# Entry of a layer's attention: second sequence projected with the first, rows in six banks, operands of three sequences moved within SBUF

### What is the reference?

```python
# L, B, S, D, H = 4 layers, 16 sequences of 256 rows, width 128, 16 heads of 8; all float32
def _attn(x, W_qkv, b_qkv, W_ao, b_ao):
    b, s, d = x.shape
    qkv = jnp.einsum('bsd,od->bso', x, W_qkv) + b_qkv
    qkv = qkv.reshape(b, s, 3, H, DH)
    q = jnp.moveaxis(qkv[:, :, 0], 2, 1)
    k = jnp.moveaxis(qkv[:, :, 1], 2, 1)
    v = jnp.moveaxis(qkv[:, :, 2], 2, 1)
    scores = jnp.einsum('bhqd,bhkd->bhqk', q, k) * SCALE
    wts = jax.nn.softmax(scores, axis=-1)
    o = jnp.einsum('bhqk,bhkd->bhqd', wts, v)
    o = jnp.moveaxis(o, 1, 2).reshape(b, s, d)
    return jnp.einsum('bsd,od->bso', o, W_ao) + b_ao

for l in range(L):
    m = _mamba(x, ...)
    x = _ln(x + m, g1[l], be1[l])
    a = _attn(x, W_qkv[l], b_qkv[l], W_ao[l], b_ao[l])
    x = _ln(x + a, g2[l], be2[l])
    h = jax.nn.gelu(jnp.einsum('bsd,fd->bsf', x, W_f1[l]) + b_f1[l], approximate=False)
    x = x + jnp.einsum('bsf,df->bsd', h, W_f2[l]) + b_f2[l]
```

### Which lines change?

The projection of sequence 1 follows that of sequence 0 directly, into bank 6 beside bank 7; that of sequence 2 takes the hook where sequence 1 stood. The rows of sequence 0 and of the first half of sequence 1 go as twelve pairs over six banks, all reduced by VectorE from PSUM (before, two banks for sequence 1, with a ScalarE copy of every fourth row). The operands of sequences 0, 1 and 2 of each layer go straight from `hqks` to `hqk` within SBUF, as sixteen transfers of 48 KB (four head groups `j` by four `g`), with a semaphore for each `j`; the rows wait for a head group and not for the whole. The send of sequence 0's maxima stands behind sequence 1's transfers and ahead of sequence 2's (before, behind all three scatters), and GpSimd splits the maxima ahead of sequence 2's parts. The scratch in DRAM has two halves, used in turn from sequence 3 on.

```diff
--- before.py
+++ after.py
@@ -290,7 +290,7 @@
         mneed = at("mneed", [P, 2], where=w)
 
         ps = ctx.enter_context(nc.psum_tensor("ps", [P, 8, CH], F32))
-        hqk_d = nc.dram_tensor("hqk_scratch", (4, GROUPS, DH, 3, 2, SEQ), F32, kind="Internal").ap()
+        hqk_d = nc.dram_tensor("hqk_scratch", (2, 4, GROUPS, DH, 3, 2, SEQ), F32, kind="Internal").ap()
         slot_d = nc.dram_tensor("slot_scratch", (SLOTS * RANK, ROW), F32, kind="Internal").ap()
         back_d = nc.dram_tensor("back_scratch", (2 * TOK + SPARE * P, D), F32, kind="Internal").ap()
         rank_d = nc.dram_tensor("rank_scratch", (BATCH * HEADS, SEQ), F32, kind="Internal").ap()
@@ -480,6 +480,10 @@
 
             return 2 + 3 * (b % 2)
 
+        def direct(l, b):
+
+            return 192 * l + (64 * b + 80)
+
         def cleared(l):
 
             return l * 2 + 4
@@ -576,18 +580,19 @@
             sp.dma_start(gw[:], gw_d).then_inc(load_g, 16)
 
             def head_attention(l):
-                def spill(b):
+                def spill(b, r):
                     B = l * BATCH + b
                     sp.wait_ge(hd_parts, nth(hd_parts, B))
-                    sp.wait_ge(hd_scat, every(hd_scat, B - 1))
-                    sp.dma_start(hqk_d.rearrange("j g d t a n -> (j g d) (t a n)"),
+                    sp.wait_ge(hd_scat, every(hd_scat, B - 2))
+                    sp.dma_start(hqk_d[r % 2].rearrange("j g d t a n -> (j g d) (t a n)"),
                                  hqks[:].bitcast(F32).rearrange("p t a n -> p (t a n)")).then_inc(hd_spill, 16)
 
                 def scatter(b, r):
                     B = l * BATCH + b
                     sp.wait_ge(hd_spill, every(hd_spill, B))
+                    sp.wait_ge(hd_scat, every(hd_scat, B - 1))
                     sp.wait_ge(hd_sc, nth(hd_sc, B - 4, 7))
-                    rows = hqk_d.rearrange("j g d t a n -> g (d t) j (a n)")
+                    rows = hqk_d[r % 2].rearrange("j g d t a n -> g (d t) j (a n)")
                     for g in range(GROUPS):
                         sp.dma_start(hqk[r][32 * g:32 * g + 24].bitcast(F32).rearrange("p j a n -> p j (a n)"), rows[g])\
                           .then_inc(hd_scat, 16)
@@ -601,16 +606,36 @@
 
                 def step(b, r, first=False, second=False, n1=True, n2=True, n3=True):
                     if n3:
-                        spill(b + 3)
+                        spill(b + 3, (r + 3) % 4)
                     if n1:
                         send_max(b + 1, (r + 1) % 4)
                     if n3:
                         scatter(b + 3, (r + 3) % 4)
 
-                for b in range(3):
-                    spill(b)
-                    scatter(b, b)
+                def operands(b):
+
+                    B = l * BATCH + b
+                    sp.wait_ge(hd_parts, nth(hd_parts, B))
+                    sp.wait_ge(hd_sc, nth(hd_sc, B - 4, 7))
+                    for j in range(4):
+                        for g in range(GROUPS):
+                            sp.dma_start(hqk[b][32 * g:32 * g + 24, j].bitcast(F32).rearrange("p a n -> p (a n)"),
+                                         hqks[32 * j + 8 * g:32 * j + 8 * g + 8].bitcast(F32)
+                                         .rearrange("d t a n -> d t (a n)")).then_inc(chunk_in[j], 16)
+
+                def landed(b):
+                    for j in range(4):
+                        sp.wait_ge(chunk_in[j], direct(l, b))
+                    sp.sem_inc(hd_spill, 16)
+                    sp.sem_inc(hd_scat, 64)
+
+                operands(0)
+                landed(0)
+                operands(1)
                 send_max(0, 0)
+                landed(1)
+                operands(2)
+                landed(2)
                 heads(sp, step, lambda: None)
 
             with sp.Fori(0, LAYERS) as l:
@@ -815,10 +840,9 @@
                 down(NC - 1, 1)
 
             def head_attention(l, part="middle"):
-                def project_qk(b):
-                    B = l * BATCH + b
-                    mm(ps[:, 7, 0:SEQ], T("wq"), xa[:, ds(b * SEQ, SEQ)], start=True, stop=True)
-                    mm(ps[:, 7, SEQ:CH], T("wk"), xa[:, ds(b * SEQ, SEQ)], start=True, stop=True).then_inc(hd_qk, 1)
+                def project_qk(b, bank=7):
+                    mm(ps[:, bank, 0:SEQ], T("wq"), xa[:, ds(b * SEQ, SEQ)], start=True, stop=True)
+                    mm(ps[:, bank, SEQ:CH], T("wk"), xa[:, ds(b * SEQ, SEQ)], start=True, stop=True).then_inc(hd_qk, 1)
 
                 def project_v(b):
                     pe.wait_ge(hd_xs, nth(hd_xs, l * BATCH + b))
@@ -827,10 +851,10 @@
                                   start=True, stop=True)
                     last.then_inc(hd_vp, 1)
 
-                def row(o, r, qt, banks=2):
+                def row(o, r, qt, bank=0):
 
                     j, g = ORDER[o] // 4, ORDER[o] % 4
-                    return mm(ps[:, o % banks, qt * SEQ:(qt + 1) * SEQ],
+                    return mm(ps[:, bank + o % 2, qt * SEQ:(qt + 1) * SEQ],
                               hqk[r][32 * g:32 * g + 24, j, 0, qt * P:(qt + 1) * P],
                               hqk[r][32 * g:32 * g + 24, j, 1, :], start=True, stop=True)
 
@@ -840,11 +864,13 @@
                     if o % 4 == 0:
                         pe.wait_ge(hd_max[1], nth(hd_max[1], l * BATCH + b, o // 4 - 1))
 
-                def rows(b, o, r):
-                    if o % 2 == 0:
-                        freed(b, o)
-                    row(o, r, 0)
-                    row(o, r, 1).then_inc(hd_am, 1)
+                def first_rows(pair):
+
+                    b, o = pair // 8, 2 * pair % HEADS
+                    pe.wait_ge(hd_max[0], nth(hd_max[0], l * BATCH, pair - 3))
+                    for u in range(2):
+                        row(o + u, b, 0, 2 * (pair % 3))
+                        row(o + u, b, 1, 2 * (pair % 3)).then_inc(hd_am, 1)
 
                 def score(s, r, kt):
 
@@ -898,7 +924,11 @@
                     for p in range(8):
                         if p == 0:
                             pe.wait_ge(hd_mx, every(hd_mx, B))
-                        if p == 4 and n2:
+                        if p == 0 and second:
+                            pe.wait_ge(hd_scat, every(hd_scat, B + 1))
+                        if p in (4, 6) and first:
+                            pe.wait_ge(chunk_in[p // 2 - 2], direct(l, 2))
+                        elif p == 4 and n2:
                             pe.wait_ge(hd_scat, every(hd_scat, B + 2))
                         ahead, o, ra = (1, 8 + 2 * p, (r + 1) % 4) if p < 4 else (2, 2 * p - 8, (r + 2) % 4)
                         both = n1 if p < 4 else n2
@@ -961,17 +991,14 @@
                     pe.wait_ge(m3_res, every(m3_res, l * NC + (NC - 1)))
                     pe.wait_ge(ln_aff, nth(ln_aff, l * (2 * NC)))
                     project_qk(0)
+                    project_qk(1, 6)
 
                 def first_v():
                     pe.wait_ge(hd_q, nth(hd_q, l * BATCH, 1))
                     project_v(0)
 
-                def second_qk():
+                def third_qk():
                     pe.wait_ge(hd_v, nth(hd_v, l * BATCH))
-                    project_qk(1)
-
-                def third_qk():
-                    pe.wait_ge(hd_q, nth(hd_q, l * BATCH + 1, 1))
                     pe.wait_ge(ln_aff, nth(ln_aff, l * (2 * NC) + 1))
                     project_qk(2)
 
@@ -984,25 +1011,25 @@
                     out(15)
 
                 if part == "begin":
-                    return [first_qk, first_v, second_qk, third_qk]
+                    return [first_qk, first_v, third_qk]
                 if part == "end":
                     return [last_sums, last_out]
 
                 pe.wait_ge(ln_aff, every(ln_aff, l * (2 * NC) + (NC - 1)))
-                pe.wait_ge(hd_scat, every(hd_scat, l * BATCH))
-                for o in range(HEADS):
-                    if o == 8:
+                for pair in range(8):
+                    if pair % 2 == 0:
+                        pe.wait_ge(chunk_in[pair // 2], direct(l, 0))
+                    if pair == 4:
                         pe.wait_ge(hd_q, nth(hd_q, l * BATCH + 2, 1))
                         value_bias()
-                    if o % 2 == 0:
-                        pe.wait_ge(hd_max[0], nth(hd_max[0], l * BATCH, o // 2 - 3))
-                    row(o, 0, 0, 6)
-                    row(o, 0, 1, 6).then_inc(hd_am, 1)
-                pe.wait_ge(hd_bo, nth(hd_bo, l))
-                maxima(0)
-                pe.wait_ge(hd_scat, every(hd_scat, l * BATCH + 1))
-                for o in range(8):
-                    rows(1, o, 1)
+                    first_rows(pair)
+                for pair in range(8, 12):
+                    if pair % 2 == 0:
+                        pe.wait_ge(chunk_in[pair // 2 - 4], direct(l, 1))
+                    if pair == 11:
+                        pe.wait_ge(hd_bo, nth(hd_bo, l))
+                        maxima(0)
```

(32 more changed lines are left out.)

### What does the profiler show before the change?

The page is one execution under the profiler, slowest core; times in us unless marked ns, Lnnn a source line. Parts: engine busy times, 40 slices in busy tenths (PEclk is TensorE's granted clock), DMA queues, the critical chain, the costliest instruction groups (busy, mean ns, idle before and its releaser), DMA issues.

```text
span 2554.2 us, 49078 instructions
## 1 busy us (share of the span) xinstructions
PE 2078.3 (81%) x15147; PEld 1374.5 (54%) x15147; DVE 1663.6 (65%) x2423; ACT 1601.1 (63%) x2588; POOL 703.6 (28%) x980
## 2 busy tenths in 40 slices
PE   6968888987888996888998788896795578896794
PEld 4534446644444753444664344464584357774584
DVE  4568866667884765887666788577542377757441
ACT  6448888646888844888874688885462215454361
POOL 0123321022332002332102233204665120005574
PEclk8979999998999997999999799998897789998897
DMA  3034320013340003332001333022233000023323
GB/s 120 5 106 126 116 65 7 10 60 114 114 122 13 10 0 111 115 120 72 7 10 55 107 121 119 21 57 59 72 103 104 1 21 14 1 44 70 102 70 132
DMA packets 116959, 172.13 MB, mean 67 GB/s; under 512 B 13728, under 2 KB 75168, under 8 KB 116512
## 3 DMA queue, kind: packets, MB, share of 16 engines
q1 hardware_dynamic: 107552, 150.66, 20.6%
q0 software_dynamic: 9216, 19.02, 2.1%
HBM read 85.19 MB, written 82.35 MB: 66 GB/s over the span
## 4 chain that ended last, share of the span: by engine, by line
PE 54%; DVE 18%; POOL 11%; issue 8%; DMA 4%; ACT 2%; SPq 1%; DVEq 1%; POOLq 0%; ACTq 0%
DVE hmx L1904 11%; PE ps L865 10%; PE ps L833 9%; POOL back_scratch L2444 6%; POOL slot_scratch L2439 5%; PE ps L766 2%; PE ps L730 2%; PE ps L736 2%; PE ps L681 2%; PE ps L687 2%; PE ps L1266 1%; PE ps L1243 1%; PE ps L1158 1%; PE ps L717 1%; PE ps L1191 1%
## 5 line engine op out<-in xcount | busy, mean ns | idle before, releaser
L1477 ACT ACTIVATE hpt<-ps 128x1024 f32<-128x1024 f32 x512 | 518.9, 1022 | 29.4 <-PE ps L852 26.4
L833 PE MATMUL ps<-hqk 24*128 24x256 f32 x2048 | 273.9, 352 | 145.2 <-DVE hmx L1904 125.3
L1904 DVE TENSOR_REDUCE hmx<-ps 128x4 f32<-128x1024 f32 x272 | 330.8, 1225 | 70.8 <-PE ps L833 63.8
L833 PEld LDWEIGHTS ps<-hqk 24*128 24x128 f32 x2048 | 165.4, 202 | 357.5 <-DVE hmx L1904 233.7
L865 PE MATMUL ps<-hpt,hvx 128*32 128x256 f32 x4096 | 282.2, 394 | 0.0
L852 PE MATMUL ps<-hqk 26*128 26x256 f32 x2048 | 264.2, 338 | 1.6 <-ACT hpt L1477 1.6
L1501 ACT ACTIVATE hrow<-ps 128x512 f32<-128x512 f32 x240 | 143.3, 597 | 141.5 <-PE ps L833 141.5
L1897 DVE TENSOR_REDUCE hmx<-ps 128x2 f32<-128x512 f32 x240 | 166.3, 693 | 77.3 <-PE ps L833 77.3
L2444 POOL DMA_INDIRECT back_scratch<-ys,xslot x160 | 153.2, 958 | 86.8 <-issue 47.9
L1913 DVE TENSOR_REDUCE hmx<-hrow 128x2 f32<-128x512 f32 x240 | 165.1, 688 | 12.0
L852 PEld LDWEIGHTS ps<-hqk 26*128 26x128 f32 x2048 | 157.3, 190 | 20.2 <-issue 12.6
(11 more groups left out here) (326 smaller groups left out, 5241.3 us busy)
## 6 DMA issues: line engine op xcount, KB each, us to landing
hqk_scratch<-hqks SPq DMA_DIRECT2D x64, 768.0 KB, 3.2
hqk<-hqk_scratch SPq DMA_DIRECT2D x256, 192.0 KB
slot_scratch<-filler SPq DMA_DIRECT2D x10, 1040.0 KB, 16.2
xslot<-slot_scratch SPq DMA_DIRECT2D x20, 520.0 KB, 4.1
yback<-back_scratch SPq DMA_DIRECT2D x32, 256.0 KB, 4.4
mw<-mw_in SPq DMA_DIRECT2D x10, 516.5 KB, 3.7
w12raw<-w_in SPq DMA_DIRECT2D x1, 2560.0 KB, 9.1
back_scratch<-ys,xslot POOLq DMA_INDIRECT x160, 2.2
```

The lines of the kernel that those rows point to most:

```text
L833: return mm(ps[:, o % banks, qt * SEQ:(qt + 1) * SEQ], hqk[r][32 * g:32 * g + 24, j, 0, qt * P:(qt + 1) * P], hqk[r][32 * g:32 * g + 24, j ...
L1477: A(hpt[:, j, g:g + 2, :, :], ps[:, 2 + g:4 + g, :], ACT.Exp, scale=QSCALE).then_inc(hd_exp, 1)
L1904: V.tensor_reduce(hmx[:, r].rearrange("p t (g j) -> p g t j", j=4)[:, g:g + 2, :, j], ps[:, bank:bank + 2, :].rearrange("p x (t k) -> p x ...
```

### What were the times without the change?

| | |
|---|---|
| time, median of 3 runs | 2562.02 us (2561.22 to 2579.89) |
| the profiled execution: its time | 2555.84 us |
| its span | 2554.2 us, 49078 instructions |
| mean granted TensorE clock | 0.922 of full speed |
| PE busy | 2078.3 us (81%) |
| DVE busy | 1663.6 us (65%) |
| ACT busy | 1601.1 us (63%) |
| POOL busy | 703.6 us (28%) |

### Faster or slower?

Slower: a run takes 1.4% more time than it did.

| | before | after |
|---|---|---|
| time, median of 10 runs | 2566.71 us (2561.22 to 2579.89) | 2600.63 us (2593.93 to 2610.05) |
| ratio | | 1.0136, 95% interval 1.0113 to 1.0159 |
| profiled execution: its time, its span | 2555.84, 2554.2 us | 2613.61, 2611.6 us |
| mean granted TensorE clock in it | 0.922 | 0.906 |

The kernel became 34 us slower.

A forecast was written before the change was run, and what follows sets the result against it. At each layer's attention entry a chain of handoffs, no engine, was the bound. Step 0 5.4 us earlier, less costs of 0.5 and 0.5 us, net about 4.4 us a layer, 18 us over four: 2544 us, range 2535 to 2558.

The forecast's parts named there:

- The price of an issue: On SyncE, at each layer's entry: sequence 2's sixteen transfers take about 6 us of issue, at a scatter's 0.39 us each.
- The chain behind it: Sequence 3's parts wait for sequence 2's transfers, sequence 1's maxima behind them on GpSimd; may cost TensorE 0.5 us.
- The send of the maxima ahead of sequence 2's transfers: Layer 0's entry: send at about 158.7 us, landing within 3.2 us after 0.7 us of issue; step 0 5.4 us earlier.
- The projection inside the norm: First half of the norm, where TensorE is the chain: 1.1 us of projection makes the rows start some 0.5 us later.
- The other side: Sixteen transfers issued or landing much slower, say 0.7 us each: 5 us lost a layer, 2582 us; slower by over 1% 0.05.

### Why was the prediction wrong?

The prediction was 2544 us, 18 us faster; measured were 2600.63 us against 2566.71, 34 us slower. The main cause is the issue of the direct transfers: 48 a layer, 0.73 us each on SyncE, in rounds that wait for each other. With these replaced by the old spill and scatters (through the two halves of the scratch), all else of the change kept, the kernel took 2540.66 us, 60 us less.

**The price of an issue: the step that failed.** The prediction priced sixteen transfers at the 0.39 us of a scatter, about 6 us a sequence. They took 11.64 us: the timeline after has 16 of them in one row, and each lasts 0.68 us with some 0.05 between.

```profile
L622 SPq DMA_DIRECT2D hqk<-hqks x192: 681/681/905, 136.6 to 1475.1; - x192
```

That line of the view of the tile `hqks` gives minimum, median and maximum of an issue in ns; the old spill's 768 KB take 347 ns to issue. A scatter's price was carried to a transfer of another shape and other ends, which no row of the kernel before had. Cutting the same bytes into 32 transfers gave 0.72 us each, into 48 gave 0.67 us: within these shapes it is a cost of the transfer, not of bytes. The Trainium skill, "DMA: Bandwidth & Descriptors", section "Measured (HBM→SBUF, 128 partitions, SWDGE, issued from GpSimd)", warns that transfers under 64 KB are dominated by their descriptors. These have 48 KB and come from another engine, and what was dear here is their issue on SyncE, not the move of their bytes. The runs agree so far that small transfers pay a price that their bytes do not set; a third of the rows, and of the bytes, takes off only 0.06 us of it.

**The chain behind it: left out.** The prediction saw that sequence 3's parts wait for sequence 2's transfers and gave this 0.5 us. It is the binding chain. There is one buffer for parts, freed when all sixteen have landed. In layer 0 each sequence took about 14 us from its first issue until GpSimd had the buffer again (the last of the sixteen landed about 3 us after its own issue began), and between two rounds GpSimd took 2.7 us for the next parts: three rounds run from 136.57 to 184.73. With a spill GpSimd had the buffer again about 3.3 us after the issue in the kernel before. In layer 0, sequence 3's parts began at 184.73 instead of 171.61 us, 13.1 us later; sequence 1's maxima stand behind them on GpSimd, and TensorE stopped 7.33 us for them. The split of sequence 2's maxima, in step 1, came at 203.25 instead of 192.95, 10.3 us later; the two traces were 0.2 us apart ahead of the entry. From the timeline of GpSimd, before and then after:

```profile
171.61 0.61 POOL L2360 CAST hqks<-hqk 128x512 fp32r<-128x512 f32 x1 [14.38 <-DVE hqk L1920]
...
192.95 0.21 POOL L2382 CAST hhl<-hmx 128x32 fp32r<-128x32 f32 x1 [1.96 <-DVE hmx L1913]
```

```profile
203.25 0.21 POOL L2406 CAST hhl<-hmx 128x32 fp32r<-128x32 f32 x1 [1.78 <-DVE hmx L1938]
```

Up to the last split of maxima of each layer, the trace after lost 10.3, 15.8, 16.6 and 13.7 us in layers 0 to 3 against the trace before: 56 us, of the 57 us between the two spans. These two executions lie further apart than the medians, whose difference is 34 us.

**The stop was only where the chain showed first.** With sequence 1's maxima put ahead in the same kernel the 7.33 us stop vanished, and the kernel still took 2596.84 us, 0.9% more than the kernel before: TensorE stopped 4.84 us for sequence 3's operands a step later.

**The clock.** Before, TensorE's granted clock was 0.73 of full speed from 178 to 188 us and 1.00 from 188 to 198. After, the stop falls where it would have risen. Stretches of layer 0 before, of layer 0 after, then of layer 1 after (window, length, busy us of PE, PEld, DVE, ACT, POOL, granted clock, DMA share, GB/s):

```profile
178.00:188.00 10.00, 8.27 (x86) 4.51 (x86) 6.97 (x9) 6.16 (x8) 0.40 (x1) 0.73 0.39 84
188.00:198.00 10.00, 7.66 (x107) 3.90 (x104) 8.19 (x11) 8.69 (x12) 3.43 (x7) 1.00 0.21 85
```

```profile
178.00:188.00 10.00, 1.34 (x16) 0.77 (x17) 2.61 (x3) 1.62 (x2) 2.97 (x6) 0.50 0.26 41
188.00:198.00 10.00, 9.79 (x74) 5.22 (x74) 4.30 (x6) 4.84 (x6) 0.40 (x1) 0.53 0.55 161
198.00:208.00 10.00, 7.67 (x104) 3.70 (x96) 8.18 (x11) 8.70 (x12) 3.44 (x7) 1.00 0.21 84
```

```profile
624.00:634.00 10.00, 8.66 (x67) 3.66 (x66) 5.88 (x7) 5.67 (x7) 3.04 (x6) 0.50 0.20 80
634.00:644.00 10.00, 8.98 (x99) 4.68 (x98) 6.93 (x10) 7.17 (x11) 2.18 (x3) 0.81 0.36 82
```

0.50 is the 1.2 GHz level, 1.00 the 2.4 GHz one. In layer 1 half speed lasted to about 638 us (an estimate from the 0.81 of the last stretch), and the time between the splits of sequences 2 and 3 was 3.4 us longer than in layer 0 (17.1 against 13.7 us); in layers 2 and 3 it was 17.1 and 17.2 us. Before, it was 13.7 us in layers 0 and 1 and 14.8 us in the other two. The Trainium skill, "TensorE: Matmul & The Clock Gate", section "What's actually happening", calls the low clock the default that activity lifts; the traces agree that it stays low through a stop and returns some time after work resumes. How much of the 34 us is clock was not measured apart.

**What was right.** The send of the maxima ahead of sequence 2's transfers, with empty queues, does start step 0 earlier: with the spills put back step 0 started at 162.10 us, against 167.66 before the change; the prediction had 162.3. Two small misses cancel in this: the send went out at 159.26 instead of 158.7, and step 0 followed 2.84 us behind it instead of 3.6. The 2.84 us lie within the bound taken from a spill (3.2 us of landing). The projection inside the norm delays the rows by 0.4 us, of which 0.2 us was there ahead of the entry; 0.5 was forecast. But only part of the gain comes from the place of the send: with the spills back and the send behind all the scatters again the kernel took 2554.46 us, still 0.5% less than before the change. There the spill of sequence 1 went at 143.69 instead of 147.85 us and that of sequence 2 at 151.43 instead of 157.55, so SyncE was free when the maxima were ready. The earlier projection and the two halves of the scratch, by which a spill no longer waits for the landing of the scatter before it, act together in this; their shares were not measured. The prediction counted the projection only as a cost and the two halves not at all.

**The other side.** The prediction named this very failure, 0.7 us an issue, at 5 us a layer and 2582 us, and gave a loss of over 1% a chance of 5%. The cause was the right one. Its price of 20 us was well below the 34 measured, and half of the 10.3 us seen in layer 0, for the same reason as above: only the first two sequences' transfers were followed, not the third's. And a rate that no row showed deserved more than one chance in twenty.

### What carries over to other kernels?

Before replacing a few large DMAs by many small ones, multiply their number by an issue time taken from a row of the same shape and the same ends; where no row has it, give the doubled price a real chance. Then follow the buffer they read: if it is freed only by the last landing, the issue time of every round adds to the next. When one wait of a chain is removed and the time stays, look for the next consumer of the same chain; here only fewer issues brought the time back.

### What did the runs show of the hardware?

- A transfer within SBUF from 8 partitions of `hqks` into rows of `hqk` takes 0.68 us to issue on SyncE with three 2 KB or 1 KB runs a source partition (24 rows), and 0.62 us with one run of 2 KB (8 rows); a spill of 768 KB to DRAM takes 0.35 us and a scatter of 192 KB about 0.38 us. What in the transfer sets the difference stays open.
- Sixteen of them moved 768 KB at a mean of about 68 GB/s over the 11.64 us of their issue, for the issue set the rate; the last landed about 3 us after its issue began.
- Behind the same small send (two transfers of 16 KB) TensorE went on 2.84 us after the start of its issue with empty queues, and 5.04 us after it behind four scatters of 768 KB in all.
